# A two-layer vision transformer, 64 images: the third token tile's embedding, weight split and transposes move one score bank forward in each step; the second value projection and the transposes of the normalized output move to the step's end

**Profile.** One profiled execution on the slowest core, in us unless ns is written; L12 is line 12 of the kernel. 1 busy time (PEld: TensorE's weight loads), 2 busy tenths in 40 slices (PEclk: granted clock), 3 DMA queues, 4 the chain that ended last, 5 costly groups with the idle time before them and its releaser, 6 DMA issues. The chain is left out here.

```text
span 3392.6 us, 73793 instructions
## 1 busy us (share of the span) xinstructions
PE 2938.4 (87%) x27030; PEld 2593.1 (76%) x27030; DVE 1925.0 (57%) x4983; ACT 1325.6 (39%) x2996; POOL 936.7 (28%) x1645
## 2 busy tenths in 40 slices
PE   4889989899899968499999388888888888779999
PEld 3777778787777767499999367777777677679999
DVE  3667667676676657533333266666666666344443
ACT  1344434444344411133333144444445444423333
POOL 4333233233332237400000433333333333100010
PEclk8899999999999965599999679999999999989999
DMA  4666656656666443212121266675666676311111
GB/s 124 137 156 143 151 140 149 156 139 150 148 145 149 96 161 110 89 51 59 57 58 56 64 132 140 143 142 125 143 145 135 131 148 134 87 39 49 49 52 38
DMA packets 323505, 383.31 MB, mean 113 GB/s; under 512 B 57346, under 2 KB 293282, under 8 KB 310914
## 3 DMA queue, kind: packets, MB, share of 16 engines
q1 hardware_dynamic: 308738, 358.08, 45.5%
q0 software_dynamic: 9472, 19.38, 2.2%
q10 hardware_dynamic: 4992, 1.82, 0.3%
HBM read 247.55 MB, written 129.76 MB: 111 GB/s over the span
## 5 line engine op out<-in xcount | busy, mean ns | idle before, releaser
L642 DVE TENSOR_REDUCE a_mx<-a_ps_b 128x2 f32<-128x394 f32 (+1 forms) x1024 | 569.9, 562 | 315.3 <-PE a_ps_b L730 305.5
L452 ACT ACTIVATE a_probs<-a_ps_c 128x394 f32<-128x394 f32 (+1 forms) x1024 | 511.7, 505 | 425.5 <-PE a_ps_c L730 421.9
L770 PE MATMUL a_ps_work<-a_xs,a_wqk 128*96 128x394 f32 x1280 | 308.0, 373 | 119.5 <-DVE a_xs L607 45.2
L725 PE MATMUL a_ps_b<-a_KT,a_QT 96*128 96x197 bf16 (+1 forms) x3072 | 362.6, 228 | 17.8 <-DVE a_mx L642 9.5
L725 PE MATMUL a_ps_c<-a_QT,a_KT 99*128 99x197 bf16 (+1 forms) x3072 | 365.3, 229 | 2.9 <-DMA a_QT<-a_mT 1.5
L770 PEld LDWEIGHTS a_ps_work<-a_xs,a_wqk 128*96 128x96 f32 x1280 | 198.7, 171 | 195.7 <-DVE a_rest L624 71.4
L730 PE MATMUL a_ps_b<-a_mask_q,a_ident_b 128*128 128x256 bf16 (+1 forms) x1024 | 306.1, 299 | 0.0
L730 PE MATMUL a_ps_c<-a_mask_k,a_ident_b 128*128 128x256 bf16 (+1 forms) x1024 | 304.9, 298 | 0.0
L725 PEld LDWEIGHTS a_ps_b<-a_KT,a_QT 96*128 96x128 bf16 (+1 forms) x3072 | 248.2, 110 | 58.5 <-DVE a_mx L642 18.5
L725 PEld LDWEIGHTS a_ps_c<-a_QT,a_KT 99*128 99x128 bf16 (+1 forms) x3072 | 215.6, 109 | 85.0 <-issue 48.9
L394 POOL TENSOR_TENSOR a_parts<-a_rest,a_parts 96x788 bf16<-96x788 f32 x128 | 201.5, 1574 | 222.0 <-ACT a_parts L476 221.7
(11 more groups left out here) (182 smaller groups left out, 5569.3 us busy)
## 6 DMA issues: line engine op xcount, KB each, us to landing
scratch<-a_parts SPq DMA_DIRECT2D x384, 147.8 KB, 4.7
a_QT<-scratch SPq DMA_DIRECT2D x384, 147.8 KB, 4.7
a_KT<-scratch SPq DMA_DIRECT2D x384, 147.8 KB, 4.1
a_patches<-in_patches SPq DMA_DIRECT2D x99, 480.0 KB, 5.0
h_attn<-a_y SPq DMA_DIRECT2D x128, 96.0 KB
e_x<-sorted_x SPq DMA_DIRECT2D x37, 288.0 KB, 2.8
sorted_y<-e_y SPq DMA_DIRECT2D x37, 288.0 KB, 2.2
f_h<-h_attn SPq DMA_DIRECT2D x33, 288.0 KB, 3.0
```

Of the source, the lines that this page charges most:

```text
L452: nc.scalar.activation(dst[:, heads[0]:heads[0] + n], ps_c[k % 2][0:size, 0:n * width].rearrange("p (h q) -> p h q", h=n), ACT.Exp, scale= ...
L642: nc.vector.tensor_reduce(mx[0:size, g, t, heads[0]:heads[0] + n], ps_b[k % 2][0:size, 0:n * width].rearrange("p (h q) -> p h q", h=n), AX ...
L725: mm(bank[0:l1 - l0, n * width:(n + 1) * width], left[0:depth, hd, at + l0:at + l1], right[0:depth, hd, at + r0:at + r1], start=(n == 0), ...
L770: last = mm(ps_work[0:KC, 0:G], wqk[:, ws, c * KC:(c + 1) * KC].bitcast(F32R), xs[:, x, at:at + G].bitcast(F32R), start=(n == 0), stop=(n ...
```

**Starting point.**

| | before |
|---|---|
| time, median of 3 runs (lowest to highest) | 3394.2 us (3388.61 to 3395.06) |
| the profiled execution: its time, its span | 3394.47 us, 3392.6 us |
| TensorE matmul (PE) busy | 2938.4 us, 87% |
| TensorE weight load (PEld) busy | 2593.1 us, 76% |
| VectorE (DVE) busy | 1925.0 us, 57% |
| ScalarE (ACT) busy | 1325.6 us, 39% |
| GpSimd (POOL) busy | 936.7 us, 28% |
| stretch 100 to 1000 us (attention 0): PE, DVE, ACT busy; granted TensorE clock | 814.96, 611.35, 386.76 us; 0.99 |
| stretch 2100 to 2800 us (attention 1): PE, DVE, ACT busy; granted TensorE clock | 616.52, 448.09, 340.86 us; 0.96 |

**Reference program.**

```python
h = tokens(x) @ W.T + b                       # 64 images, 196 patches of 768 values -> 192
h = concat(cls_tok, h)                        # 64 x 197 x 192
h = h + attention0(layernorm(h))              # 12 heads of 16, rope, causal
h = h + experts(layernorm(h))                 # top 1 of 4, 192 -> 768 -> 192, exact gelu
h = h + attention1(layernorm(h))              # 12 heads of 16, causal, no rope
h = h + ffn(layernorm(h))                     # 192 -> 768 -> 192, masked weights, tanh gelu

def attention(x):                             # per head
    scores = q @ k.T / sqrt(16), causal
    return concat_heads(softmax(scores) @ v) @ W_o.T
```

**Change tried.** It moves whole calls within a step, on three engines alike, and changes none of them. Before bank 10 now stands the first value projection (and its copy on ScalarE), with the third tile's embedding right behind the bank, ahead of the weighted values; the third tile's statistics follow the maximum of bank 10. Its transposes stand before bank 14 and its split follows the exponential of bank 13 on ScalarE and the maximum of bank 14 on VectorE. The transposes of the normalized output and the second value projection stand behind bank 15.

```diff
@@ ScalarE
                 second_part(i, 1)
                 exponentials(o, 9)
                 normalized(v, 1)
+                value(i, 0)
                 exponentials(o, 10)
-                value(i, 0)
                 outputs(o, 0)
                 exponentials(o, 11)
                 first_part_of_tile(tile_at(s, 1))
                 exponentials(o, 12)
                 maxima(m, 0)
                 exponentials(o, 13)
+                first_part_of_tile(tile_at(s, 2))
                 exponentials(o, 14)
+                exponentials(o, 15)
                 normalized(o, 0)
-                first_part_of_tile(tile_at(s, 2))
                 value(i, 1)
-                exponentials(o, 15)
                 first_part_of_tile(tile_at(s, 3))
@@ VectorE
                 normalize(tile_at(s, 1))
                 largest(9)
                 largest(10)
+                statistics(tile_at(s, 2))
                 largest(11)
                 second_part_of_tile(tile_at(s, 1))
-                statistics(tile_at(s, 2))
                 largest(12)
                 normalize(tile_at(s, 2))
                 largest(13)
                 divide(o, 0)
+                residual(v, 1)
                 largest(14)
-                residual(v, 1)
+                second_part_of_tile(tile_at(s, 2))
                 largest(15)
-                second_part_of_tile(tile_at(s, 2))
                 statistics(tile_at(s, 3))
@@ TensorE
                 project_output(v, 0)
                 both(9)
                 transpose_normalized(v, 1)
+                project_v(i, 0)
                 both(10)
-                project_v(i, 0)
+                embedding(tile_at(s, 2))
                 weigh_values(o, 0)
                 both(11)
-                embedding(tile_at(s, 2))
                 transpose_tile(tile_at(s, 1), i)
                 both(12)
                 transpose_maxima(m, 0)
                 transpose_outputs(o, 0)
                 both(13)
                 project_output(v, 1)
+                transpose_tile(tile_at(s, 2), i)
                 both(14)
+                both(15)
                 transpose_normalized(o, 0)
-                transpose_tile(tile_at(s, 2), i)
                 project_v(i, 1)
-                both(15)
                 embedding(tile_at(s, 3))
                 transpose_tile(tile_at(s, 3), i)
```

**Estimate beforehand.** TensorE was taken to set the pace in both attention phases; net 1.3 and 1.1 us a step over 32 steps each gave 43 and 36 us, so 3394 became 3315, and with some 7 us kept back 3322 us, range 3280 to 3370.

**Effect.** Change in run time: -3.9%.

| | before | after |
|---|---|---|
| time, median (lowest to highest) | 3394.63 us (3388.61 to 3395.57), 4 runs | 3258.97 us (3254.56 to 3266.05), 4 runs |
| ratio of the times, 95% interval | | 0.9606 (0.9585 to 0.9626) |
| the profiled execution: its span | 3392.6 us | 3256.7 us |
| granted TensorE clock, 1990 to 2690 us (attention 1) | 0.96 | 0.99 |

The kernel is 136 us faster; 72 us were forecast. TensorE's waits after, in two stretches of 850 us and 750 us (200 to 1050 us, attention 0; 1950 to 2700 us, attention 1); the columns are total us, times and longest us. These are the lines that answer to the earlier trace rows.

What follows compares the result with a forecast made beforehand.

Steps and rivals of the forecast that it cites:

- three waits in each phase: TensorE's waits in every step that the new order removes: together 2.1 us a step in attention 0, 1.9 in attention 1.
- the wait for the embedding: Attention 0: transposed maxima wait 0.91 us a step for the third tile's embedding to be read from the shared bank; goes.
- the wait for the third tile's split: First query projection waits for the third tile's split, 0.78 us a step in attention 0; goes, as the split ends earlier.
- the wait for the division: Attention 1: transposes of the normalized output wait 1.11 us a step for the division; goes.
- Of the residual sum the second value projection: Second value projection waits 0.41 us a step in attention 0 for the residual sum; goes, standing two banks behind it.
- one wait would be new: First value projection waits for the first image's residual sum to leave the shared bank: about 0.77 us a step, both phases.
- the two waits at the end of the step: Attention 0: first query projection's wait for the split, 0.78 us, and second value projection's for the residual sum, 0.41 us.
- 7 held back: Whole kernel: some 7 us of the gain kept back for waits not seen, moving 3315 us to 3322.
- The rival that was feared: Relieved waits return later in the step, new 0.77 us stays over 64 steps: 49 us more, about 3443 us; slower 0.08.

**Why the prediction had the right mechanism and about half the size.**

The main cause of the 136 us is that TensorE, which sets the pace of both attention phases, no longer waits at the end of each step. With the second half of the change alone (the third tile's transposes and split ahead of bank 14, the second value projection and the transposes of the normalized output behind bank 15) the kernel took 3272.27 us against 3393.71 us; with the first half alone (first value projection, embedding and statistics earlier) it took 3358.11 us. The two gains, 121 and 36 us, overlap by some 22 us. The overlap lies in attention 1 (959.6 us before, 886.7 and 931.3 with either half, 882.4 with both), where both halves end TensorE's wait for VectorE's division.

The forecast said that three waits in each phase would go. They did, nearly everywhere: the wait for the embedding, the wait for the third tile's split (left in 2 of about 25 steps), the wait for the division. Of the residual sum the second value projection no longer waits.

It said that one wait would be new, the first value projection's for the residual sum, at 0.77 us a step in both phases. It came, listed at 0.44 us in attention 0 and 0.8 us in attention 1. Putting the projection back behind bank 10 in attention 1 alone saved 17 us in all and 0.56 us a step, so this term was charged 0.2 us too high there.

The step that failed is the pricing of the old waits: their listed idle (the idle time that the profile's list of TensorE's waits gives), averaged over the stretch, was taken as what they cost, 2.1 us a step in attention 0 and 1.9 in attention 1, and the clock that they cost was put at nothing. With the whole change but the first value projection left behind bank 10 in attention 1, so that the new wait is nearly gone there, a step at full clock went from 30.06 us to 27.36 us: ending the three old waits was worth some 2.7 us, not 1.9. In attention 0 the two waits at the end of the step, priced at 1.2 us, were worth 1.9 (34.95 to 33.05 us with the second half alone). With the whole change a step lost 1.95 us in attention 0 and 2.14 us in attention 1, where 1.3 and 1.1 had been forecast. Three things were missing.

- A wait costs more than its listed idle. Where the first query projection waited 0.84 us, the matmul behind it came 1.07 us later than in an undisturbed step. A wait of 2.3 us, put back into the change by moving VectorE's division behind the last maximum of the step, made a step at full clock 2.5 us longer. Two waits listed at 0.84 and 0.41 us were worth 1.90 us together: 1.07 us the first; 0.66 us the second, with the transposes beside it (2.27 us from the transposes ahead of the value projection to the matmul behind it, without the wait 1.61 us for the same instructions); 0.11 us by which the normalized output's transposes behind bank 14 had come late for the division, too short for the list; the other 0.06 us were not traced.
- The average hid the true size. In attention 1 the wait for the split is 0.84 us at full clock and about 0.5 us in a step whose clock had fallen, since TensorE then arrives later; the mean of 0.63 us mixed the two.
- The waits also cost clock in attention 1. Behind the 1.1 us wait for the division TensorE's granted clock fell to 0.50 for some 3 us, that is to 1.2 of 2.4 GHz, in 11 of the 25 steps that are alike (the phase has 31; left out are two at either end and two with a fourth token tile); these 11 took 31.3 us in the mean, the other 14 took 30.1; with the change none of the 25 lost its clock, which is 13 us. The first half of the change alone makes this plain: it ended that wait, a step at full clock lost only 0.30 us, and yet attention 1 lost 28 us, with no fallen clock in the 25 steps. The other way round, the 2.3 us wait put back by the late division took 3.9 us in a step that lost its clock and 2.5 us in the next one that kept it. The Trainium skill ("TensorE: Matmul & The Clock Gate", Part 1, the HAM clock gate) says that a monitor sets TensorE's clock by how busy it has recently been, and at half rate when it is idle. This trace agrees in the order: busy 1.73 of 3.00 us ahead of the fall, a granted clock of 0.50 behind it. It does not show why the same wait cost no clock in 14 of the 25 steps.

In numbers: the forecast was 43 us for attention 0 and 36 for attention 1, less 7 held back for waits that did not come. Attention 0 gave 51 and attention 1 gave 77, and 7 us fell outside the two phases. That is 8, 41, 7 and 7 us, up to rounding the 64 us between forecast and result. In attention 1 shorter steps at full clock gave 54 us, the clock of the 11 steps 13 and the six steps at the ends and with a fourth tile 10. In attention 0 the 25 like steps gave 48 us of the 51: the two steps with a fourth tile, in which TensorE waits 2.7 us for that tile before and after, gained 0.1 and 0.4 us, and the last step, in which the clock now falls, took 1.7 us longer.

The rival that was feared, that relieved waits only come back later in the step, did not come about at the end of the step: of its old waits only those of the query projections for VectorE stand as they stood, about 0.4 to 0.7 us each. It does hold for the embedding in attention 0. There the forecast netted 0.91 us relieved against 0.77 us new, 0.14 us, and the first half alone shortened a step by 0.13 us (34.95 to 34.82). That is near by luck: the new wait was listed at 0.44 us only, and the rest of the relief went into delays around bank 10 and the embedding that are too short for the list.

**What to carry to other kernels.**

Where one engine sets the pace, measure a wait from start to start, from the instruction ahead of it to the one behind it, against a place where the same instructions follow each other undisturbed: here 0.84 us listed were 1.07 us. What an order without the wait gives back is another number, and can be less, as the 0.56 us for a wait listed at 0.8 us show. Look at the granted clock behind each wait of TensorE that returns in every step, and read step lengths at full clock apart from those that lost it, as an average mixes them. When a wait names an engine, look at what that engine waited for a few instructions earlier: the wait of TensorE for the division began with VectorE doing 0.97 us of statistics and then standing 0.42 us for the deviation made from them, and the statistics could have been issued a bank earlier.

**What the runs showed of the hardware that was not expected.**

In a stream where TensorE is busy some 90% of a step (33.38 of 36.92 us), one wait of 1.1 to 2.3 us can drop its granted clock from 1.00 to 0.50, and it does so in some steps and not in others that look alike: 36.92 us and 35.51 us for two neighbouring steps with waits of 2.31 and 2.32 us. The price of the drop was 1.4 us in that step, and 1.2 us in the mean of 11 steps behind a wait of 1.1 us.
